# A decoder's attention tail put in another order, and two pieces of expert weights split earlier

### What does this kernel compute?

```python
x = _layernorm(x + _L1_xattn_ref(x, ctx, ...))      # 8 pairs of heads, codes rounded to fp8
x = _layernorm(x + _L1_ffn_ref(x, w_gate, w1, w3, w2))

def _L1_ffn_ref(hidden_states, w_gate, w1, w3, w2): # E = 8, TOPK = 2, H = 256, I = 512
    logits = SOFTCAP * jnp.tanh((x @ w_gate) / SOFTCAP)
    probs = jax.nn.softmax(logits, axis=-1)
    _, idx = jax.lax.top_k(probs, TOPK)
    mask = jax.nn.one_hot(idx, E, dtype=probs.dtype).sum(-2)
    weights = probs * mask
    for e in range(E):
        h = jax.nn.silu(x @ w1[e]) * (x @ w3[e])
        out = out + h @ w2[e] * weights[:, e:e + 1]
```

### What was edited?

In the attention's last four units the products of the output rows come after the products of values and scores of the same step, with four filler products ahead of them and three behind the turning of the last two units' probabilities (before: seven ahead of the output rows); fifteen fillers at the end in place of ten. ScalarE normalises the finished rows in place of VectorE, one step later, with a shift that GpSimd works out; the last row is normalised by VectorE, and its two stores are issued at the start of the gate stage. The splits of `w2`, and of four experts' up weights (pieces 5 and 6), run as twelve jobs in the four self sets, three for each set. Pieces 5 and 6 are then loaded as high parts and rests (4 MB in place of 2 MB) ahead of `w2`, and neither ScalarE nor VectorE splits them.

```diff
-WARM_UNITS, WARM_PRODUCTS, WARM_AT_END, BY_PE = 4, 7, 10, (0, 2, 3, 7)
+WARM_UNITS, WARM_PRODUCTS, WARM_AT_END, BY_PE = 4, (3, 4), 15, (0, 2, 3, 7)
+BY_LOAD = (5, 6)
+WITH_HIGH = tuple(q for q in range(UP_PIECES) if q not in BY_LOAD)
...
-        def w2_half(u):
-            return slice(0, I) if u.b == 3 else slice(I, 2 * I) if u.b == 13 else None
+        def job(u, steps):
+            k = steps.index(u.b) if u.b in steps else None
+            return None if k is None or u.w >= PAIRS else 3 * u.w + k
+        def half_of_job(u):
+            k, later = job(u, (2, 6, 13)), job(u, (3, 8, 14))
+            return (k, 0) if k is not None else None if later is None else (later, 1)
...
                 def store_rows(u):
-                    if not u.last:
+                    if not u.last or u.b == B - 1:
                         return
...
+                def late_output(u):
+                    if u.n >= UNITS - WARM_UNITS:
+                        keep_warm(u, WARM_PRODUCTS[1])
+                        products_of_rows(u)
+
+                def turn_p_warm(u):
+                    turn_p(u)
+                    if u.n >= UNITS - WARM_UNITS // 2:
+                        keep_warm(u, WARM_PRODUCTS[0])
...
-                in_steps([(queries, 0), (keys_values, 0), (turn_p, 3), (turn_q, 1), (turn_k, 1), (keep_warm, 5), (output, 5), (values, 3),
-                          (scores, 1)])
+                in_steps([(queries, 0), (keys_values, 0), (turn_p_warm, 3), (turn_q, 1), (turn_k, 1), (output, 5), (values, 3),
+                          (scores, 1), (late_output, 5)])
...
-                in_steps([(turned_q, 2), (turned_k, 2), (prepare, 0), (context_high, 0), (scaled, 4), (exps, 2), (turned_p, 3)])
+                def row_normed(u):
+                    if u.last and u.b < B - 1:
+                        act.wait_ge(s_shift, u.b + 1)
+                        act.activation(X[:, u.b, :], X[:, u.b, :], ACT.Identity, bias=shift[:, u.b:u.b + 1],
+                                       scale=scale[:, u.b:u.b + 1]).then_inc(s_normed, 1)
+                in_steps([(turned_q, 2), (turned_k, 2), (prepare, 0), (context_high, 0), (scaled, 4), (row_normed, 8), (exps, 2),
+                          (turned_p, 3)])
...
-                in_steps([(rounded, 5), (deviation, 0), (prepare, 0), (context_low, 0), (normalise, 2), (row_deviation, 6)])
+                    pool.tensor_scalar(fall[:, b], mean_var[:, u.b, 0:1], -1.0, None, ALU.mult).then_inc(s_fall, 1)
...
+                    pool.tensor_tensor(shift[:, b], fall[:, b], scale[:, b], ALU.mult).then_inc(s_shift, 1)
+                in_steps([(rounded, 5), (row_deviation, 7), (deviation, 0), (prepare, 0), (context_low, 0), (normalise, 2)])
...
                 in_steps([(row_moments, 6), (apply_kv, 1), (maxima, 2), (query_statistics, 0), (clamp, 4), (key_statistics, 0), (power, 4),
-                          (magic, 4), (reciprocals, 2), (rounding, 4), (residual, 5), (row_normed, 7), (apply_q, 0)])
+                          (magic, 4), (reciprocals, 2), (rounding, 4), (residual, 5), (apply_q, 0)])
...
+    def load_split(self, sp, io):
+        sp.wait_ge(self.split_stored, 16 * 2 * (E + PIECE * len(BY_LOAD)))
+        for k, q in enumerate(BY_LOAD):
+            i, e = self.place(q)
+            stored = slice(E + k * PIECE, E + (k + 1) * PIECE)
+            for part, name in ((self.high, "split_high"), (self.low, "split_low")):
+                sp.dma_start(part[:, i, e, :].bitcast(F32), io[name][stored].rearrange("e p n -> p e n")).then_inc(self.up_loaded[q], 16)
...
+                for name in ("rows_x", "sums"):
+                    sp.dma_start(io[name][(B - 1) * S:B * S, :], X[:, B - 1, :]).then_inc(experts.stored, 16)
                 sp.dma_start(gate[:, :, 0:E], io["w_gate"].rearrange("(k p) n -> p k n", p=P)).then_inc(d_gate, 16)
...
-                experts.load_up(sp, io, range(UP_PIECES // 2, UP_PIECES))
+                experts.load_up(sp, io, WITH_HIGH[UP_PIECES // 2:])
+                experts.load_split(sp, io)
                 experts.load_w2(sp, io)
...
-                pe.wait_ge(experts.s_lo, UP_PIECES - len(BY_PE))
+                pe.wait_ge(experts.s_lo, len(WITH_HIGH) - len(BY_PE))
+                for q in BY_LOAD:
+                    pe.wait_ge(experts.up_loaded[q], 32)
...
                 experts.split_low(dve, 4)
-                experts.split_low(dve, 5)
-                experts.split_low(dve, 6)
```

More of the change, by code:

```diff
@@ L163, in build @@
         if stop > 3:
-            for name in ("w2_high", "w2_low"):
-                io[name] = nc.dram_tensor(name, (E, P, 2 * I), F32, kind="Internal").ap()
+            for name in ("split_high", "split_low"):
+                io[name] = nc.dram_tensor(name, (E + 2 * PIECE, P, 2 * I), F32, kind="Internal").ap()
         io["centred"] = nc.dram_tensor("centred", (2 * PAIRS, P, PIECES, UW), F32, kind="Internal").ap()
@@ L182, in build @@
                     rows_stored = nc.alloc_semaphore(name="rows_stored")
-                    w2_stored = nc.alloc_semaphore(name="w2_stored")
-                    layer(quant_layer, row_stats, quant, rows_stored, w2_stored)
+                    split_stored = nc.alloc_semaphore(name="split_stored")
+                    layer(quant_layer, row_stats, quant, rows_stored, split_stored)
         args.pop("XT")
         if stop > 5:
-            experts = Experts(ctx, sbuf, nc, rows_stored, w2_stored)
+            experts = Experts(ctx, sbuf, nc, rows_stored, split_stored)
             layer(gate_layer, experts)
@@ L1448, in constants, with quant_layer @@
         return ins
-def quant_layer(row_stats, quant, rows_stored, w2_stored, nc, io, sem, sbuf, **args):
+def quant_layer(row_stats, quant, rows_stored, split_stored, nc, io, sem, sbuf, **args):
     args = dict(nc=nc, io=io, sem=sem, sbuf=sbuf, **args)
@@ L1459, in quant_layer @@
             round_codes(inner, xq, quant, **args)
-        attention(xq, row_stats, quant, rows_stored, w2_stored, **args)
+        attention(xq, row_stats, quant, rows_stored, split_stored, **args)
 def round_codes(ctx, xq, quant, nc, io, sem, sbuf, X, XT, small, ident, ps, col, cols):
@@ L1577, in in_steps, with attention @@
                 stage(Pair(step - lag))
-def attention(xq, row_stats, quant, rows_stored, w2_stored, nc, io, sem, sbuf, X, XT, small, ident, ps, col, cols):
+def attention(xq, row_stats, quant, rows_stored, split_stored, nc, io, sem, sbuf, X, XT, small, ident, ps, col, cols):
     ctx = ExitStack()
@@ L1621, in attention @@
         spread = sbuf(ctx, "row_spread", [P, B], F32)
-        scale = sbuf(ctx, "row_scale", [P, B], F32)
+        scale, fall, shift = (sbuf(ctx, "row_" + n, [P, B], F32) for n in ("scale", "fall", "shift"))
+        s_fall, s_shift, s_last_normed = sem("u_fall"), sem("u_shift"), sem("u_last_normed")
         s_row, s_mean, s_spread, s_scale, s_normed = (sem("u_" + n) for n in ("row", "mean", "spread", "scale", "normed"))
@@ L1638, in context, with source @@
             return b if 0 <= b < B else None
-        def w2_half(u):
-            return slice(0, I) if u.b == 3 else slice(I, 2 * I) if u.b == 13 else None
+        def job(u, steps):
[4 more added lines that the diff above has]
+            return (k, 0) if k is not None else None if later is None else (later, 1)
+        def source(n):
+            if n < E:
+                return io["w2"][n, :, :].rearrange("(k p) n -> p k n", p=P), IB
+            q, e = BY_LOAD[(n - E) // PIECE], (n - E) % PIECE
+            return io[("w1", "w3")[q % 2]][q // 2 * PIECE + e, :, :].rearrange("(k p) n -> p k n", p=P), CB
         def piece(u, first, every, count):
@@ L1655, in load_weights, with load_job, store_job @@
                         weights.load_rows(sp, u.w + 1)
[L1657 to L1670, removed]
+                def load_job(u):
+                    n = job(u, (0, 4, 9))
+                    if n is not None:
+                        if n:
+                            sp.wait_ge(split_stored, 16 * 2 * n)
+                        weight, k = source(n)
+                        sp.dma_start(w2_low[:, :].bitcast(F32).rearrange("p (k n) -> p k n", k=k), weight).then_inc(d_w2, 16)
+                def store_job(u):
+                    n = job(u, (3, 8, 14))
+                    if n is not None:
+                        sp.wait_ge(s_w2_low, 2 * n + 2)
+                        for name, part in (("split_high", w2_high), ("split_low", w2_low)):
+                            sp.dma_start(io[name][n, :, :], part[:, :].bitcast(F32)).then_inc(split_stored, 16)
                 def load_context(u):
@@ L1686, in store_rows @@
                         sp.dma_start(io[name][u.b * S:(u.b + 1) * S, :], X[:, u.b, :]).then_inc(rows_stored, 16)
-                in_steps([(load_w2, 0), (load_weights, 0), (load_context, 0), (store_w2, 0), (store_rows, 7)])
+                in_steps([(load_job, 0), (load_weights, 0), (load_context, 0), (store_job, 0), (store_rows, 7)])
```

(74 more changed lines are left out.)

### What does the profiler show before the change?

The page is one execution under the profiler, slowest core; times in us unless marked ns, Lnnn a source line. Parts: engine busy times, 40 slices in busy tenths (PEclk is TensorE's granted clock), DMA queues, the critical chain, the costliest instruction groups (busy, mean ns, idle before and its releaser), DMA issues. The chain is left out here.

```text
span 1423.1 us, 28274 instructions
## 1 busy us (share of the span) xinstructions
PE 1323.0 (93%) x8453; PEld 1099.1 (77%) x8470; DVE 1083.4 (76%) x2591; ACT 935.4 (66%) x3165; POOL 896.1 (63%) x1063
## 2 busy tenths in 40 slices
PE   9998878895799999999999999999999988999992
PEld 4445566663489999999999998999988865888982
DVE  5898758896788888888998888888888867444443
ACT  3997547775588887888887777777776646233331
POOL 4996237774078687786887767766766732455542
PEclk9999889998999999999999999999999999999996
DMA  9321110000101102001011020020100248577664
GB/s 343 152 119 59 36 46 2 2 2 1 60 2 40 51 1 97 1 31 68 23 64 50 1 90 2 12 79 2 46 1 24 75 169 304 128 165 169 162 161 135
DMA packets 55159, 105.83 MB, mean 74 GB/s; under 512 B 5052, under 2 KB 33668, under 8 KB 52708
## 3 DMA queue, kind: packets, MB, share of 16 engines
q1 hardware_dynamic: 46100, 84.90, 17.3%
q0 software_dynamic: 7488, 10.23, 4.5%
q10 hardware_dynamic: 1424, 8.91, 1.5%
HBM read 75.58 MB, written 28.44 MB: 73 GB/s over the span
## 5 line engine op out<-in xcount | busy, mean ns | idle before, releaser
L1839 ACT ACTIVATE pr_<-ps,neg_ 128x128 f32<-128x128 f32 x512 | 180.9, 365 | 72.7 <-DVE neg_ L1961 72.7
L1856 ACT ACTIVATE y<-ps,invsm 128x128 bf16<-128x128 f32 x512 | 145.9, 368 | 63.1 <-PE ps L1766 62.9
L1902 POOL TENSOR_TENSOR rstd<-var,half 128x6 f32<-128x6 f32 x128 | 172.3, 1346 | 10.2 <-POOL var L1897 0.4
L1913 POOL TENSOR_TENSOR z<-t,m 128x512 fp32r<-128x512 f32 x128 | 148.7, 1162 | 1.7 <-DVE t L1987 1.7
L1897 POOL TENSOR_TENSOR var<-stat,deps 128x6 f32<-128x6 f32 x128 | 25.5, 199 | 194.8 <-DVE stat L1941 194.8
L1748 PEld LDWEIGHTS ps<-qkt 128*128 128x128 f32 x1024 | 134.0, 191 | 10.3 <-ACT qkt L1823 2.7
L1777 PE MATMUL ps<-phi,z 128*128 128x256 f32 x512 | 138.3, 303 | 0.2 <-POOL z L1913 0.2
L1748 PE MATMUL ps<-qkt 128*128 128x128 f32 x1024 | 135.3, 275 | 2.3 <-ACT qkt L1831 2.1
L1906 POOL TENSOR_TENSOR pr_<-pr_,rec_ 128x512 f32<-128x512 f32 x128 | 133.4, 1042 | 3.4 <-DVE rec_ L1968 3.4
L1766 PE MATMUL ps<-XT 128*128 128x256 f32 x512 | 131.7, 379 | 0.9 <-ACT XT L1847 0.8
L1777 PE MATMUL ps<-plo,z 128*128 128x256 f32 x512 | 127.3, 279 | 0.0
(11 more groups left out here) (349 smaller groups left out, 3999.8 us busy)
## 6 DMA issues: line engine op xcount, KB each, us to landing
f_w_low<-w_low SPq DMA_DIRECT2D x39, 512.0 KB
centred<-raw_weights ACTq DMA_DIRECT2D x8, 1024.0 KB, 3.9
w_low<-w_dram SPq DMA_DIRECT2D x8, 1024.0 KB, 10.3
aw_st<-centred SPq DMA_DIRECT2D x7, 1024.0 KB, 6.1
raw_weights<-wself_dram SPq DMA_DIRECT2D x4, 1024.0 KB, 13.7
raw_weights<-wcross_dram SPq DMA_DIRECT2D x4, 1024.0 KB, 14.4
w_rest<-w_dram SPq DMA_DIRECT2D x8, 512.0 KB
w_high<-w_top SPq DMA_DIRECT2D x8, 512.0 KB, 2.7
```

What stands on the lines that cost most here:

```text
L1839: ins = act.activation(pr[:, u.par, h, :], bS[:, h * S:(h + 1) * S], ACT.Exp, bias=neg[:, u.par, h:h + 1], accum_out=tot[:, u.par, h:h + 1])
L1856: ins = act.activation(y[:, u.par, h * S:(h + 1) * S], bO[:, h * S:(h + 1) * S], ACT.Copy, scale=invsm[:, head:head + 1])
L1902: pool.tensor_tensor(rstd[:, u.par, 0:6], v, half[:, :], ALU.pow).then_inc(s_rstd, 1)
L1913: pool.tensor_tensor(z[:, u.par, :], t[:, u.par, :], m[:, u.par, :], ALU.subtract).then_inc(s_z, 1)
```

### How long did it take before?

| what | us |
|---|---|
| median of 3 runs | 1425.39 (1424.55 to 1426.04) |
| the profiled execution | 1424.85, its span 1423.1 |
| PE, DVE, ACT, POOL busy in the span | 1323.0, 1083.4, 935.4, 896.1 |
| first load of the gate stage issued | 1160.48 |
| the experts' first product (L2309) starts | 1204.68 |

### What was predicted before the run?

TensorE was taken to bound the attention. Gains of 1.5 (norm), about 1 (stores) and 0.7 us (experts) against 1.8 lost in the drain summed to about -1.4 us: 1424.0 us, 1419.5 to 1428.0 in 8 of 10 cases.

### Faster or slower?

Slower: a run takes 0.75% more time than it did.

The changed kernel took 1436.85 us (1436.36 to 1437.76, four runs) against 1425.72 us before: a ratio of 1.0075, with a 95% interval of 1.0056 to 1.0093. It is slower by about 11 us. The profiled execution spans 1435.5 us, against 1423.1 before.

The account below looks back on a forecast made before the run.

Parts of the forecast that it names:

- the one on the extra split jobs: Attention's self sets: extra splits load GpSimd, busy 58.55 of 66 us at its fullest, but are spread over units; counted as nothing.
- The row norm taken from VectorE gives back 1.5 us in the last weight set.: Attention's last weight set: TensorE idles 2.04 us of 66; taking the row norm from VectorE returns most, 1.5 us.
- The drain loses 1.8 us, because the last clamp must wait for an older residual.: Attention's end: VectorE must add the residual of two units earlier before the last clamp; about 1.8 us lost.
- Moving the last row's stores returns about 1 us, less some for the gate.: Attention's end: moving the last row's stores out returns about 1 us, less some for the gate's later load.
- The experts' start is set by the gather, not by VectorE; 0.7 us gained.: Experts' start: two of three subtractions go, but the first product waits for a gathered tile; 0.7 us gained.
- The rival that was named: Larger loads still run at the gathers, each landing some 3 us later, and the drain loses 1.8; 1429 us; slower 0.21.

### Why was the prediction wrong?

The forecast was 1424.0 us, no change; the kernel took 1436.85 us. The step that failed is the one on the extra split jobs: they load GpSimd in the self sets, are spread over units, and so "I count nothing". The jobs were weighed by the busy time of the engines that do the splitting. Most of their cost, 12.48 us, came from the queue that loads and stores for them; and the engines were not free either, at about 1.8 us.

**The main cause** of the slowdown is one stall in the last self set (the last of the four weight sets in which the split jobs run). SyncE issues its list in order; there a context load that waits for GpSimd stood ahead of a job's store, which went out at 681.63 us although its data were done at 669.18. The next job's load had to wait for that store, ScalarE waited 12.17 us for the load, and TensorE 10.56 us for what ScalarE did next; with the restart at the lower clock (granted 0.50) 12.48 us were lost. With the context loads issued two units later, and nothing else altered, the changed kernel took 1425.97 us, the same as the kernel before (ratio 1.000, 0.9984 to 1.0015). With only the store put ahead of the context load ScalarE's wait fell to 6.05 us and the kernel took 1433.99 in a single run, as the next context load then stood ahead of the job's load. Before the change, one job spread over sixteen units left the same queue order without harm: its load was issued at the head of a set and used three units later, and its store waited until the set's end. Three jobs to a set tie a load to a store a unit earlier.

The smaller cost of the jobs is left when the stall is gone: with the context loads later, the last self set took 93.79 us in place of 91.98, with GpSimd named in TensorE's waits. That the jobs are its cause is read from the traces and was not tested by itself.

The other terms of the sum, from the traces:

- *The row norm taken from VectorE gives back 1.5 us in the last weight set.* Right in kind, and larger: TensorE's idle time there went from 2.04 us in 66 to 0.01, and the set took 93.30 us in place of 96.12, 2.8 us less. The waits of TensorE that went were for VectorE. The set lost its split of `w2` as well, but the three sets ahead of it, which lost theirs too, took 97.81 us before and after.
- *The drain loses 1.8 us, because the last clamp must wait for an older residual.* Right: from the last queries to the last norm it took 1.97 us more, and with the former order of products and fillers put back 1.7 us of that came back.
- *Moving the last row's stores returns about 1 us, less some for the gate.* The 1.10 us came, but the price was mis-sized: the sum counted the whole 1 us and nothing for the gate. With the two stores, 256 KB, ahead of it, the first piece's load landed later and the gate stage grew by 2.18 us. With the stores put behind the loads the stage took 8.7 us, as in the kernel before (8.79).
- *The experts' start is set by the gather, not by VectorE; 0.7 us gained.* The gather did set it: with two subtractions gone TensorE's first transpose of a gathered tile waited 2.89 us for that tile. The gain did not come: from the router's first operation to the first product it took 35.36 us before and 35.76 after, and 35.4 to 37.2 in the traces of the variants.

The rival that was named, larger loads slowing the gathers by some 3 us and 1429 us in all, is not what happened: the stretch in which the gathers lie grew by 0.40 us. Without the stall the kernel took 1425.97 us, near the 1424.0 of the forecast. That is in part luck: two losses that the sum left out, 1.8 us for the jobs and 2.2 for the gate, and a gain of 0.7 that did not come, stand against a norm that gave back 1.3 us more than forecast.

The attention's first set took 88.19 us in the changed kernel and 89.99 before; the granted clock was 1.00 after and 0.86 before, between 376 and 400 us. With the context loads later it was 0.86 again and the set took 90.01 us, so these 1.8 us are not put down to the change.

### What carries over to other kernels?

When work is added that needs transfers, price the issuing queue as well as the engines: follow every list that is taken in order, and for each entry ask what the entries ahead of it wait for. A load that depends on a store, which stands behind a prefetch waiting for a free slot, can hold up the whole pipeline for two units, here 12.48 us, whatever room the engines have. A prefetch that stands in its queue before its slot can be free gains nothing there and holds up what follows it.

### What did the runs show of the hardware?

ScalarE did nothing for 12.17 us behind one late load, though later work in its list had its inputs: the products of values that its next scaling reads were done at 680.01 us, and it read them at 692.30. The Trainium skill, in "TensorE: Matmul & The Clock Gate", section "Architectural detail: the array is 16× 32×32, not 1× 128×128", says that ScalarE's and VectorE's queues are strictly first in, first out; this trace agrees.

The issue of a gather by GpSimd took 1.68 to 1.90 us while VectorE ran its 6.68 us of subtractions in the kernel before, and 0.95 us afterwards; in the changed kernel, with two subtractions gone, the third gather took 0.95 us at once. The Trainium skill, in "SBUF — State Buffer", section "Who interferes with whom", says that a VectorE instruction with two inputs in SBUF contends with a GpSimd instruction that reads SBUF. The trace fits that, but no run isolated it; and the sooner issue did not bring the first products forward.
